# Expert search of a transformer block: the second score list sorted to rank eight only, and a pair's first sum waiting for one head

**Trace summary.** The page is one execution under the profiler, slowest core; times in us unless marked ns, Lnnn a source line. Parts: engine busy times, 40 slices in busy tenths (PEclk is TensorE's granted clock), DMA queues, the critical chain, the costliest instruction groups (busy, mean ns, idle before and its releaser), DMA issues.

```text
span 885.8 us, 17812 instructions
## 1 busy us (share of the span) xinstructions
PE 740.5 (84%) x5270; PEld 463.6 (52%) x5270; DVE 681.3 (77%) x2603; ACT 556.7 (63%) x1440; POOL 497.4 (56%) x439
## 2 busy tenths in 40 slices
PE   6677777777777777777998899999889899998987
PEld 4433455555555555554565466666533566665533
DVE  0848799999999999997435789899434899999423
ACT  3665455555555555555445889898653898988632
POOL 4001577777777777777832576767232667676100
PEclk8677799999999999999998999999999999999999
DMA  9500000000000000000000000000000000000001
GB/s 275 178 0 0 1 0 2 1 0 0 0 0 0 0 0 0 0 0 1 1 1 1 1 1 0 0 0 1 2 0 1 3 0 0 0 0 1 1 1 47
DMA packets 17691, 11.57 MB, mean 13 GB/s; under 512 B 6082, under 2 KB 16748, under 8 KB 17516
## 3 DMA queue, kind: packets, MB, share of 16 engines
q1 hardware_dynamic: 15932, 11.02, 4.0%
q10 hardware_dynamic: 1712, 0.01, 0.1%
HBM read 9.98 MB, written 1.05 MB: 12 GB/s over the span
## 4 chain that ended last, share of the span: by engine, by line
PE 47%; DVE 22%; ACT 20%; issue 8%; DMA 1%; ACTq 1%; POOL 1%; DVEq 0%; POOLq 0%
PE PS L984 32%; DVE arena L1663 13%; ACT PS L832 10%; PE PS L988 7%; ACT arena L705 4%; PE PS L1281 4%; PE PS L1311 3%; DVE nmx L1823 2%; DVE cand L1645 2%; ACT arena L847 2%; DVE PS L1649 1%; DMA cols<-in_L_c 1%; ACTq L573 1%; ACT rstd L598 1%; ACT HT L608 0%
## 5 line engine op out<-in xcount | busy, mean ns | idle before, releaser
L705 ACT COPY arena<-PS 128x512 f32<-128x512 f32 x256 | 131.7, 600 | 136.6 <-PE PS L984 136.6
L442 POOL TENSOR_TENSOR arena<-arena 128x1024 f32<-128x1024 f32 x64 | 150.8, 2357 | 110.9 <-DVE arena L1663 110.9
L984 PE MATMUL PS<-ZA,ZB 64*128 64x512 f32 x512 | 132.5, 633 | 75.3 <-DVE arena L1663 54.7
L1663 DVE SCALAR_TENSOR_TENSOR arena<-PS,thr,arena 128x1024 f32<-128x1024 f32 x128 | 158.5, 1280 | 23.8 <-ACT arena L705 21.1
L984 PEld LDWEIGHTS PS<-ZA,ZB 64*128 64x128 f32 x512 | 50.9, 191 | 117.1 <-issue 117.1
L832 ACT ACTIVATE PS<-PS,nmx 128x128 f32<-128x128 f32 x256 | 87.0, 342 | 23.9 <-DVE nmx L1823 23.9
L511 POOL TENSOR_TENSOR arena<-arena 128x256 f32<-128x256 f32 (+1 forms) x128 | 76.0, 594 | 46.2 <-ACT arena L803 33.6
L442 POOL TENSOR_TENSOR rotL<-arena 128x1024 f32<-128x1024 f32 x32 | 75.5, 2358 | 2.8
L517 POOL TENSOR_TENSOR arena<-arena,rr 128x512 f32<-128x512 f32 x32 | 34.4, 1074 | 65.3 <-ACT rr L821 65.3
L988 PEld LDWEIGHTS PS<-ident,rotL 128*128 128x128 f32 x512 | 60.7, 192 | 9.4 <-issue 6.5
L448 POOL TENSOR_TENSOR arena<-arena,x_tok 128x1024 f32<-128x1024 f32 x15 | 35.3, 2353 | 49.4 <-ACT arena L710 49.4
(11 more groups left out here) (220 smaller groups left out, 1790.0 us busy)
## 6 DMA issues: line engine op xcount, KB each, us to landing
rot_s<-in_rotary SPq DMA_DIRECT2D x1, 2048.0 KB
wqkv_s<-in_L_ffn_wqkv SPq DMA_DIRECT2D x1, 1536.0 KB
x_tok<-in_L_attn_x SPq DMA_DIRECT2D x4, 256.0 KB, 3.9
rotL<-in_L_ffn_wq SPq DMA_DIRECT2D x1, 1024.0 KB, 9.0
out<-x_tok SPq DMA_DIRECT2D x4, 256.0 KB, 2.3
wmod_s<-in_L_wmod SPq DMA_DIRECT2D x2, 384.0 KB, 6.5
w_s<-in_L_ffn_w SPq DMA_DIRECT2D x1, 682.0 KB
arena<-in_L_ffn_expert_down SPq DMA_DIRECT2D x1, 512.0 KB, 11.1
```

What stands on the lines that cost most here:

```text
L442: nc.gpsimd.tensor_tensor(out, a, b, ALU.add).then_inc(added_ready, 1)
L705: A.copy(head_s[2 * p + j][:, n * CH:(n + 1) * CH], bank(2 * j + n)).then_inc(pair_ready, 1)
L984: return nc.tensor.matmul(o, w, m, start=start, stop=stop)
L1663: V.scalar_tensor_tensor(out=head_s[h], in0=PS[:, 2 * j * CH:2 * (j + 1) * CH], scalar=thr[:, u, h:h + 1], in1=head_s[h], op0=ALU.is_ge, o ...
```

**Timings so far.**

| | us |
|---|---|
| median of 3 runs | 882.44 (882.39 to 883.52) |
| the profiled execution, its own time | 887.59 |
| its span, first to last instruction | 885.8 |

**Reference program.**

```python
sim = jnp.einsum('bthpd,hkpd->pbthk', q, keys)          # 2 lists x 8 heads x 32 scores
s1, i1 = jax.lax.top_k(sim[0], 16)
s2, i2 = jax.lax.top_k(sim[1], 16)
all_idx = i1[..., :, None] * 32 + i2[..., None, :]
all_scores = s1[..., :, None] + s2[..., None, :]
final_scores, pk = jax.lax.top_k(all_scores, 16)
final_idx = take_along_axis(all_idx, pk)
hidden = gelu(x_norm @ expert_down[final_idx]) * relu(final_scores)
out = hidden @ expert_up[final_idx]
```

**Change tried.** Four things. (1) The second list is sorted to rank 8 only, into `high2` in SBUF; only the first list is dropped and sorted on to rank 16, and its ranks now lie in PSUM. (2) The candidates are built from other blocks: the largest of the first list plus all 32 raw scores of the second, read from `sims`; rank 2 with ranks 1 to 8; ranks 3 and 4 with 1 to 5; ranks 5 to 8 with 1 to 3; ranks 9 to 16 with 1. That makes 70 instead of 50 sums per head, in five operations instead of seven. (3) The steps are spread over the intervals in another way. (4) In `pair_sums` the wait is taken apart: the first matmul (bank 0) waits until head 0 of the pair before is read out, the second (bank 2) until head 1 is; the other two follow. On ScalarE `copy_sim` waits for the candidates of two tiles before, which now read the raw scores, instead of the drops.

```diff
 NE = NK * NK
 EB = NE // P
-CAND = sum(TOPK // (i + 1) for i in range(TOPK))
+PAIRS = ((1, 1, 8), (2, 2, 5), (4, 4, 3), (8, 8, 1))
+CAND = NK + sum(n * m for _, n, m in PAIRS)
 SPAN = 32
...
         xn = sb("xn", [P, 2, TILE])
         sims = sb("sims", [P, 2, 2 * EH * NK])
-        rest = sb("rest", [P, 2 * EH, NK])
-        srt = sb("srt", [P, EH, TOPK])
+        rest = sb("rest", [P, EH, NK])
+        high2 = sb("high2", [P, EH, 8])
         cand = sb("cand", [P, EH, CAND])
         cand2 = sb("cand2", [P, EH, CAND])
         thr = sb("thr", [P, 2, EH])
...
             v = PS[:, 7 * CH + start:7 * CH + start + n]
             return v.rearrange("p (a b) -> p a b", a=shape[0]) if len(shape) == 2 else v
-        srt2, top = scratch(0, EH, TOPK), scratch(EH * TOPK, EH, TOPK)
+        srt, top = scratch(0, EH, TOPK), scratch(EH * TOPK, EH, TOPK)
         reach2, cutoff = scratch(2 * EH * TOPK, EH), scratch(2 * EH * TOPK + EH, EH)
...
             def copy_sim(t, u):
                 act.wait_ge(sim_ps, t + (START + 1))
-                act.wait_ge(cut_ready, t * 2 + (START - 2))
+                act.wait_ge(cand_ready, t + (START - 1))
                 act.wait_ge(simT_ps, t + (START - 1))
                 A.copy(sims[:, u, :], bank(4)).then_inc(sim_ready, 1)
...
             def pair_sums(t, u, p):
                 pe.wait_ge(simT_ready, t + (START + 1))
-                pe.wait_ge(kept_ready, t * EH + (START + 2 * p))
-                plain(pe)
                 for n in range(2):
                     for j in range(2):
+                        if n == 0:
+                            pe.wait_ge(kept_ready, t * EH + (START + 2 * p - 1 + j))
+                            plain(pe)
                         rows = slice(2 * NK * j, 2 * NK * (j + 1))
                         mm(bank(2 * j + n), simT[rows, u, p, :], spread[rows, n * CH:(n + 1) * CH]).then_inc(pair_ps, 1)
...
                 V.scalar_tensor_tensor(out=xt, in0=bank(4, TILE), scalar=mod[:, 5:6], in1=xt,
                                        op0=ALU.mult, op1=ALU.add).then_inc(x2_done, 1)
-            def list_of(g, lo, hi):
-                return (srt2 if g % 2 else srt)[:, g // 2, lo:hi]
+            def high_of(g):
+                return high2[:, g // 2, :] if g % 2 else srt[:, g // 2, 0:8]
             def both(lots, n, op, done):
                 for lot in lots:
...
                 s = sims[:, u, :].rearrange("p (g k) -> p g k", k=NK)
                 dve.wait_ge(sim_ready, t + (START + 1))
-                both((0, 1), 2 * EH, lambda g: V.max(list_of(g, 0, 8), s[:, g, :]), high_ready)
-            def drop_high(t, u, lot):
+                both((0, 1), 2 * EH, lambda g: V.max(high_of(g), s[:, g, :]), high_ready)
+            def drop_high(t, u):
                 s = sims[:, u, :].rearrange("p (g k) -> p g k", k=NK)
-                dve.wait_ge(high_ready, t * 2 + (START + lot + 1))
-                both((lot,), 2 * EH,
-                     lambda g: V.match_replace(out=rest[:, g, :], in_to_replace=list_of(g, 0, 8), in_values=s[:, g, :],
-                                               imm_value=LOWEST), cut_ready)
+                for lot in range(2):
+                    dve.wait_ge(high_ready, t * 2 + (START + lot + 1))
+                    both((lot,), EH,
+                         lambda h: V.match_replace(out=rest[:, h, :], in_to_replace=srt[:, h, 0:8], in_values=s[:, 2 * h, :],
+                                                   imm_value=LOWEST), cut_ready)
             def sort_rest(t):
                 for lot in range(2):
                     dve.wait_ge(cut_ready, t * 2 + (START + lot + 1))
-                    both((lot,), 2 * EH, lambda g: V.max(list_of(g, 8, 16), rest[:, g, :]), low_ready)
-            def candidates(t):
+                    both((lot,), EH, lambda h: V.max(srt[:, h, 8:16], rest[:, h, :]), low_ready)
+            def candidates(t, u):
+                s = sims[:, u, :].rearrange("p (h a k) -> p h a k", a=2, k=NK)
+                V.tensor_tensor(cand[:, :, 0:NK], srt[:, :, 0:1].to_broadcast([P, EH, NK]), s[:, :, 1, :], ALU.add)
+                o = NK
                 dve.wait_ge(low_ready, t * 2 + (START + 2))
-                o = 0
-                for i in range(5):
-                    m = TOPK // (i + 1)
-                    V.tensor_tensor(cand[:, :, o:o + m], srt[:, :, i:i + 1].to_broadcast([P, EH, m]), srt2[:, :, 0:m], ALU.add)
-                    o += m
-                V.tensor_tensor(cand[:, :, o:o + 6].rearrange("p h (i j) -> p h i j", j=2),
-                                srt[:, :, 5:8].unsqueeze(3).to_broadcast([P, EH, 3, 2]),
-                                srt2[:, :, 0:2].unsqueeze(2).to_broadcast([P, EH, 3, 2]), ALU.add)
-                o += 6
-                V.tensor_tensor(cand[:, :, o:CAND], srt[:, :, 8:16], srt2[:, :, 0:1].to_broadcast([P, EH, 8]),
-                                ALU.add).then_inc(cand_ready, 1)
+                for i, n, m in PAIRS:
+                    ins = V.tensor_tensor(cand[:, :, o:o + n * m].rearrange("p h (i j) -> p h i j", j=m),
+                                          srt[:, :, i:i + n].unsqueeze(3).to_broadcast([P, EH, n, m]),
+                                          high2[:, :, 0:m].unsqueeze(2).to_broadcast([P, EH, n, m]), ALU.add)
+                    o += n * m
+                ins.then_inc(cand_ready, 1)
             def rounding(t):
-                V.tensor_reduce(reach[:, :], srt2[:, :, :], AX_X, ALU.max, apply_absolute_value=True)
-                V.tensor_reduce(reach2[:, :], srt[:, :, :], AX_X, ALU.max,
+                V.tensor_reduce(reach[:, :], srt[:, :, :], AX_X, ALU.max, apply_absolute_value=True)
+                V.tensor_reduce(reach2[:, :], high2[:, :, :], AX_X, ALU.max,
                                 apply_absolute_value=True).then_inc(reach_ready, 1)
-            def best(t):
+            def best(t, lot):
                 dve.wait_ge(cand_ready, t + (START + 1))
-                both((0, 1), EH, lambda h: V.max(top[:, h, 0:8], cand[:, h, :]), best_ready)
-                dve.wait_ge(reach_ready, t + (START + 1))
-                V.tensor_tensor(slack[:, :], reach[:, :], reach2[:, :], ALU.add).then_inc(slack_ready, 1)
-            def thresholds(t, u):
+                both((lot,), EH, lambda h: V.max(top[:, h, 0:8], cand[:, h, :]), best_ready)
+                if lot:
+                    dve.wait_ge(reach_ready, t + (START + 1))
+                    V.tensor_tensor(slack[:, :], reach[:, :], reach2[:, :], ALU.add).then_inc(slack_ready, 1)
+            def drop_best(t):
                 for lot in range(2):
                     dve.wait_ge(best_ready, t * 2 + (START + lot + 1))
                     both((lot,), EH,
                          lambda h: V.match_replace(out=cand2[:, h, :], in_to_replace=top[:, h, 0:8],
                                                    in_values=cand[:, h, :], imm_value=LOWEST), cut2_ready)
+            def thresholds(t, u):
                 for lot in range(2):
                     dve.wait_ge(cut2_ready, t * 2 + (START + lot + 1))
                     both((lot,), EH, lambda h: V.max(top[:, h, 8:16], cand2[:, h, :]), last_ready)
...
                                            in1=head_s[h], op0=ALU.is_ge, op1=ALU.mult).then_inc(kept_ready, 1)
             sort_keys(0, 0)
-            drop_high(0, 0, 0)
-            drop_high(0, 0, 1)
+            drop_high(0, 0)
             sort_rest(0)
             rms(1)
-            candidates(0)
+            candidates(0, 0)
             rounding(0)
-            best(0)
+            best(0, 0)
+            best(0, 1)
+            drop_best(0)
             thresholds(0, 0)
             def mid_normed(n, c):
...
                 keep(t, u, 0)
                 if left >= 1:
                     sort_keys(t + 1, 1 - u)
-                    drop_high(t + 1, 1 - u, 0)
+                    drop_high(t + 1, 1 - u)
                 keep(t, u, 1)
                 if left >= 1:
-                    drop_high(t + 1, 1 - u, 1)
                     sort_rest(t + 1)
+                    candidates(t + 1, 1 - u)
+                    rounding(t + 1)
+                    best(t + 1, 0)
                 keep(t, u, 2)
                 if left >= 1:
-                    candidates(t + 1)
-                    rounding(t + 1)
-                    best(t + 1)
+                    best(t + 1, 1)
+                    drop_best(t + 1)
                 if left == 0:
                     residual(t - 1, off - TILE)
                     mid_normed(2, 0)
```

**Estimate beforehand.** A chain through TensorE, ScalarE and VectorE bounds three intervals of a tile, VectorE the fourth. 21.69 falls to 19.92: 24.8 over 14 tiles plus 2.9 in tile 0 is 27.7, giving 859.9, carried to 854.7; range 850 to 868.

**Effect.** Run time went down by 2.9%.

| | before | after |
|---|---|---|
| median of the runs side by side | 882.98 (882.39 to 884.81) | 861.92 (855.66 to 862.64) |
| the profiled execution, its own time | 887.59 | 861.21 |
| its span | 885.8 | 859.5 |

The ratio is 0.971, with a 95% interval of 0.966 to 0.977: faster by 2.9%. The forecast was 854.7 with a range of 850 to 868. From profile to profile the time fell by 26.4, forecast 27.7. Every profile is one execution, and its clock is part of what it shows; a second pair of profiles stands with the experiments.

What follows compares the result with a forecast made beforehand.

Steps and rivals of the forecast that it cites:

- The chain, 5.35 to 4.87: From keep block to next keep block through TensorE and ScalarE: one copy of 0.48 leaves, so 5.35 becomes 4.87.
- one copy of four during the second head: Sign in ScalarE's trace: the early sum's copy runs while VectorE's keep block works on its second head.
- VectorE's prices: Costs of adds, sorts and drops per tile: 2.1 removed, 0.5 added for more candidates, net 1.6 less.
- Interval 0: From a tile's first keep block to its second: VectorE and chain both at 5.2, taken as 5.25.
- The two parts need one another: Sorting alone leaves the first three intervals unchanged; the wait alone leaves VectorE holding the fourth at 5.64.
- rival 1: Sums to banks 2 and 1 don't overlap; the chain stays near 5.35, only 4 gained, 878; chance 0.06.
- rival 2: VectorE's operations overlap less in the new shapes; 20.89 a tile, 868; chance 0.04.
- rival 4: The early sum never gets its lead, TensorE being busy; 21.1 a tile, 873; chance 0.05.
- Rival 3: TensorE's clock falls, some 12 more per half-clock tile; at five tiles 915; chance 0.03.
- The difference carried over: Last step: the profiled execution lies 5 above the median 882.44; carrying that over turns 859.9 into 854.7.
- Tile 0, 2.9 with bounds of 1 and 4.5: First tile, partly at half clock: the third sum runs beside the second, gaining 2.9 over four intervals.
- Tile 15, "no gain": Last tile: its fourth pair stands behind the expert output, which waits for GpSimd; no gain.

Runs made afterwards that it cites:

- a second pair of profiles: The changed kernel and the kernel before, each run once more unchanged: 862.69 (ratio 0.973) and 887.43 (ratio 1.001).
- the run with the late copy: Against the changed kernel, ScalarE's first copy of a pair waits for two sums, the early sum stays early: 883.04, ratio 0.997.
- the run with moved sorts: Against the changed kernel, eight of the sixteen sorts before a tile's second keep block go behind the previous tile's last: 860.84, ratio 0.971.
- the two runs with one part each: Kernel before with only the pair sums' wait taken apart: 875.41, ratio 0.987; changed kernel with the old wait: 884.0, ratio 0.996.
- The exchange on ScalarE: Against the changed kernel, in the last tile ScalarE copies the weights before squaring the next stage's deviations: 858.89, ratio 0.972.

**Why the prediction was right, and where it missed.**

**The chain, 5.35 to 4.87.** Right in size: 4.85 in interval 2, 4.93 in interval 3. That the copy is what is saved is shown by the run with the late copy (5.35 again). One detail was off: the copy was said to run during the second head. It starts at 209.66, when that keep block is over (206.82 + 2.48 = 209.30), and runs beside the other two sums. The prediction's own numbers said as much: a sum that starts some 1.6 after the keep, and 1.13 from sum to copy, make 2.7, more than the 2.48 of the two heads. The delay costs nothing, since the other two sums end only at 210.57 and ScalarE is idle for 0.33 before the next copy; but the sign that was named for it, one copy of four during the second head, isn't in the trace. The sign for the intervals is: VectorE is idle ahead of a keep at the end of intervals 2 and 3 only (0.14 and 0.64).

**VectorE's prices.** Right: the adds 0.90 (0.90), interval 1 4.89 (4.93), the loads from PSUM 0.08 to 0.09 each and no 0.5 in interval 0, which takes 5.20 (5.25). The Trainium skill's larger fixed part for a source in PSUM (VectorE: DVE Perf Modes, section on the TRN2 errata), by which that 0.5 was worked out, does not show in these rows.

**Interval 0.** The prediction let VectorE and the chain tie there; the run with moved sorts shows that the chain alone holds it.

**The two parts need one another.** Shown by the two runs with one part each: 0.85 and 0.22 a tile, 1.82 together.

**The rivals.** The sums to banks 2 and 1 do overlap (with the first one, three turns and a chain of 4.85), so rival 1 falls; rival 2 falls by the adds; rival 4 holds in interval 0 only. Rival 3, the clock, did not decide, but came in small, and at places that the prediction had not named. Its argument that the change leaves TensorE less idle, 2.8 a tile, was off as well: nothing is left idle in a tile, since the wait adds a turn of sums to each pair.

**What missed.** The time came out 7.2 above the forecast. One step outside the trace made 5.9 of that, the terms inside it the rest.
- *"The difference carried over."* The profiled execution of before lay 5.2 above the median that it was subtracted from, that of after 0.7 below its own; the gain that the trace shows, 26.4, is therefore 20.5 between medians (from the 882.44 that the prediction had), and 5.9 of the 7.2 are this. A difference between one execution and a median was treated as a constant that both kernels have, and it is none: single executions of before lay between 882 and 890, and the 882.44 was at their low end; from the 886.4 beside the second run of after, 862.69, the gain is 23.7. Part of the spread goes with the clock: of the 39 executions of before beside the experiments, the seven with a mean granted clock of 0.958 or less took 887.8 to 890.4, the six with 0.971 or more 883.6 to 884.8. But at 0.967 some took 882 and some 888, so what made the 5.2 stays open. Tile 0 alone is not it, as the second profile of before had a tile 0 2.8 shorter and took 887.7 all the same.
- *Tile 0, 2.9 with bounds of 1 and 4.5.* It gave 5.3 in the first pair of profiles and 2.5 in the second. The term was sized as if the clock stayed as it was. Of the 5.3, 1.8 are what every tile gains, and 3.5 go with less time at half clock: before lost 26.10 − 21.69 = 4.4 there, after 20.79 − 19.87 = 0.9. In the second profile of before this loss was 1.6. The first keep came 1.0 and 0.8 earlier where "nothing" was forecast, but it moves as far between two executions of one kernel, so no gain is shown there.
- *Tile 15, "no gain".* It was a loss: 1.65 in it, and 1.63 in the second pair of profiles. (The 3.8 behind it in the first pair did not come again.) The prediction saw that its expert output waits for GpSimd, but asked only whether the wait could shrink. It grew from 1.50 to 2.00, and TensorE came out of it at 1.2 GHz. The exchange on ScalarE took the wait and the slow stretch away together, which links them; it doesn't show that the wait is the cause. In the profiles with a wait of about 2.0 there the clock fell in five of seven, in those with 1.5 or less in none. Why two were spared stays open, and so does what sets the slow stretches behind tile 15, which come with and without that wait.

Inside the first pair the misses nearly cancel: 0.7 more from the 14 tiles, 2.4 more from tile 0, 1.0 ahead of it, 5.5 less from tile 15 on, together −1.4. In the second pair they cancel again, to 27.9. What holds in both is the gain of the 14 tiles and the loss in tile 15; that the sum of 27.7 stands so near to 26.4 and 27.9 is in part luck.

**What to carry to other kernels.**

A ring through three engines gets shorter if its first piece waits only for the part that it needs and what it feeds can run in that time: price the piece that leaves the chain, here one copy, and then look at every interval for the engine that is next, since two edits that are worth little alone can be worth more together. Subtract a gain that was read from one profile from that profile's own time, and count what lies between it and the median as uncertainty, above all where the clock changes inside the span. And where VectorE works beside GpSimd, keep one input of its two-input operations in PSUM.

**What the runs showed of the hardware that was not expected.**

- Moving a small list of 128 values a row from PSUM to SBUF made the kernel 13% slower: the adds that read it took 2.48 instead of 0.42 beside GpSimd's adds. The layout of before had one list in either memory and so never met this.
- A TensorE that is busy for 19.87 of 19.87 and fills the chain of waits was not at its limit: in another order the same matmuls ran in 19.27 a tile, again with TensorE busy throughout.
- After about 2 of idle time at one place TensorE ran at 1.2 GHz for 3.4 in five of seven profiles; with 0.65 at the same place it kept 2.4 GHz.
- Executions of one kernel differ in where the clock falls: tile 0 of before took 26.10 in one and 23.26 in the next.
